# Turning two groups of the third norm through VectorE blocks and GpSimd's DMA instead of TensorE

## What was changed

In the third norm's groups 4 and 6 the turn into channels x tokens leaves TensorE and ScalarE. VectorE turns each group in 32x32 blocks with four instructions (in its unit 8 or 10), and GpSimd, as the last thing of its unit 8 or 10, issues four DMAs that write the blocks to DRAM, waits for them, and issues four DMAs that read them back into xT. The logits and the shared gate of units 12 and 14 wait for these reads. Three smaller edits go with it: the squares of the third norm's group 0 are taken in unit 3 and not in unit 4, and GpSimd's root for it no longer stands behind its turn of the state; on TensorE the first expert tile of units 3 and 4 is issued earlier in the unit; and the turn of group 3 of the first norm comes after a block of the FFT and not inside it.

```diff
--- before.py
+++ after.py
@@ -174,7 +174,9 @@
 TURN_SLOT = {3: (6, 7)}
 NEXT_TURN = {2: (4, 5)}
 LATE = GROUPS + 2
-SPLIT = 3
+BLOCKWISE = (4, 6)
+BLOCK = 32
+EARLY_TILE = (3, 4)
 
 
 def channel_turns():
@@ -185,7 +187,7 @@
             order.append((1, k))
         if 0 <= n - 2 < GROUPS:
             order.append((2, n - 2))
-        if 0 <= n - 4 < GROUPS:
+        if 0 <= n - 4 < GROUPS and n - 4 not in BLOCKWISE:
             order.append((3, n - 4))
         for k in TURN_SLOT.get(n, ()):
             order.append((1, k))
@@ -319,6 +321,7 @@
 
         idle_rows = xT[GROUPS - 1][:, 0:P]
         last_y = [ps[4], ps[5]]
+        block_rows = [t_spec[:, TILES * i:TILES * (i + 1), :] for i in range(2)]
         last_sum, last_square = xT[0][:, 0:P + 1], xT[1][:, 0:P + 1]
 
         def routed_ps(n):
@@ -334,6 +337,7 @@
         r_key, r_rest = route_ps[:, 0:2 * LOGITS], route_ps[:, 2 * LOGITS:4 * LOGITS]
         r_gateT = route_ps[:, 4 * LOGITS:4 * LOGITS + P]
 
+        turned_rows = nc.dram_tensor("turned_rows", (len(BLOCKWISE), P, GROUP), F32).ap()
         gates = nc.dram_tensor("gates", (ROUTES, 2 * EXPERTS * TILES, P), F32).ap()
 
         x_loaded = [[sem(f"x_loaded{h}_{n}") for n in range(len(X_PARTS))] for h in range(2)]
@@ -367,6 +371,7 @@
         driven, scanned, turned, subbed = sem("driven"), sem("scanned"), sem("turned"), sem("subbed")
         z_ready, z_added = sem("z_ready"), sem("z_added")
         last_squared, last_normed = sem("last_squared"), sem("last_normed")
+        blocks_turned, blocks_written, moved = sem("blocks_turned"), sem("blocks_written"), [sem(f"moved{m}") for m in BLOCKWISE]
         meant3, squared3, pool_ve3, pool_rs3, normed3 = sem("meant3"), sem("squared3"), sem("pool_ve3"), sem("pool_rs3"), sem("normed3")
         stored = sem("stored")
 
@@ -584,10 +589,18 @@
                     last_ = nc.tensor.transpose(to_tok3[:, t * P:(t + 1) * P], zT[m % 2][:, t * P:(t + 1) * P], ident[:])
                 last_.then_inc(z_ready, 1)
 
+            def have_channels(n):
+
+                if n - GROUPS in BLOCKWISE:
+                    pe.wait_ge(moved[BLOCKWISE.index(n % GROUPS)], 16 * STRIPS)
+                else:
+                    pe.wait_ge(ch_copied, x_turn(n))
+
             def logits(r):
 
                 l = r // BATCH
-                pe.wait_ge(ch_copied, x_turn(2 * r + 1))
+                have_channels(2 * r)
+                have_channels(2 * r + 1)
                 if r == 1:
                     pe.wait_ge(logits_kept, 1)
                 elif r:
@@ -625,7 +638,7 @@
             def shared_gate(n):
 
                 l = n // GROUPS
-                pe.wait_ge(ch_copied, x_turn(n))
+                have_channels(n)
                 if n == 0:
                     pe.wait_ge(z_kept, 12)
                 else:
@@ -681,7 +694,13 @@
                                stop=(e == EXPERTS - 1))
                 return last_
 
-            def experts(n, between):
+            def expert_tile(n, t):
+
+                last_ = tile_rows(y_ps[n % 2], n, t)
+                if t == TILES - 1:
+                    last_.then_inc(y_ready, 1)
+
+            def first_expert_tile(n):
 
                 l = n // GROUPS
                 pe.wait_ge(centred, (l + 1) * (1 + EXPERTS))
@@ -692,10 +711,13 @@
                 if n == 1:
                     pe.wait_ge(z_kept, 24)
                 pe.wait_ge(h_done, 2 * n + 1)
+                expert_tile(n, 0)
+
+            def other_expert_tiles(n, between):
+
                 for t in range(TILES):
-                    last_ = tile_rows(y_ps[n % 2], n, t)
-                    if t == TILES - 1:
-                        last_.then_inc(y_ready, 1)
+                    if t:
+                        expert_tile(n, t)
                     for act_between in between.get(t, ()):
                         act_between()
 
@@ -728,13 +750,18 @@
                 else:
                     if 0 <= n - 2 < GROUPS:
                         channels(2, n - 2)
+                    if n == EARLY_TILE[1]:
+                        first_expert_tile(n)
                     if n - 1 in ROUTE_SLOT:
                         turn_logits(ROUTES_OF[ROUTE_SLOT[n - 1]][0])
                     if 2 <= n + 1 < UNITS:
-                        hidden_routed(n + 1)
+                        routed_gate(n + 1)
+                        if n == EARLY_TILE[0]:
+                            first_expert_tile(n)
+                        routed_up(n + 1)
                 if 0 <= n - 3 < GROUPS:
                     between[2 if n == 3 else 1].append(lambda: tokens3(n - 3))
-                if 0 <= n - 4 < GROUPS:
+                if 0 <= n - 4 < GROUPS and n - 4 not in BLOCKWISE:
                     between[1].append(lambda: channels(3, n - 4))
                 if n - 1 in ROUTE_SLOT and n not in NEXT_TURN:
                     between[1 if n - 2 < GROUPS else 2].append(lambda: turn_gates(ROUTE_SLOT[n - 1]))
@@ -746,7 +773,9 @@
                 if n == LAST:
                     last_experts()
                 else:
-                    experts(n, between)
+                    if n not in EARLY_TILE:
+                        first_expert_tile(n)
+                    other_expert_tiles(n, between)
 
             def keep_running(count):
 
@@ -795,9 +824,9 @@
 
                 channels(1, 2)
                 logits(0)
-                channels(1, 3)
 
             transform_block(1, "f", 4, second_turns)
+            channels(1, 3)
             turn_logits(0)
             logits(1)
             transform_block(1, "i", 0, lambda: turn_logits(1))
@@ -1042,7 +1071,6 @@
                         copy_gates(ROUTE_SLOT[n - 2])
                     if n == LATE + 1:
                         means3(n - 4)
-                    if n in (SPLIT + 1, LATE + 1):
                         squares3(n - 4)
                     if 0 <= n - 2 < GROUPS:
                         copy_channels(2, n - 2)
@@ -1078,8 +1106,7 @@
                     copy_channels(1, k)
                 if 0 <= n - 3 < GROUPS and n != LATE:
                     means3(n - 3)
-                    if n != SPLIT:
-                        squares3(n - 3)
+                    squares3(n - 3)
 
             make_forward(0)
             keep_filter(0)
@@ -1322,6 +1349,19 @@
                     pool.wait_ge(z_ready, m - 1)
                 tt(zT[m % 2], drive[0][m % 2], drive[1][m % 2], SUB).then_inc(subbed, 1)
 
+            def move_blocks(m):
+
+                turn = BLOCKWISE.index(m)
+                pool.wait_ge(blocks_turned, turn + 1)
+                whole = turned_rows[turn].rearrange("(j c) (i q) -> i c j q", c=BLOCK, i=STRIPS)
+                for i in range(STRIPS):
+                    pool.dma_start(whole[i], block_rows[turn][BLOCK * i:BLOCK * (i + 1)]).then_inc(blocks_written, 16)
+                pool.wait_ge(blocks_written, 16 * STRIPS * (turn + 1))
+                for i in range(STRIPS):
+                    target = xT[m][:].rearrange("c (t i s) -> c i t s", t=TILES, s=BLOCK)[:, i]
+                    source = turned_rows[turn][:, P * i:P * (i + 1)].rearrange("c (t s) -> c t s", s=BLOCK)
+                    pool.dma_start(target, source).then_inc(moved[turn], 16)
+
             def slot(n):
 
                 if n in NEXT_TURN:
@@ -1339,14 +1379,12 @@
                     factor_sums(0)
                 if 0 <= n - 2 < GROUPS:
                     drive_state(n - 2)
-                if n == SPLIT:
-                    turn_state(n - 2)
-                    root3(n - 3)
-                    return
                 if 0 <= n - 3 < GROUPS:
                     root3(n - 3)
                 if 0 <= n - 2 < GROUPS:
                     turn_state(n - 2)
+                if n - 4 in BLOCKWISE:
+                    move_blocks(n - 4)
 
             decay()
             for j in range(4):
@@ -1717,6 +1755,14 @@
                 dve.wait_ge(z_ready, m + 1)
                 tt(tiles(to_tok3[:]), tiles(to_tok3[:]), home(m), ADD).then_inc(z_added, 1)
 
+            def turn_blocks(m):
+
+                dve.wait_ge(normed3, m + 1)
+                rows = block_rows[BLOCKWISE.index(m)].rearrange("p j (t s) -> p t j s", s=BLOCK)
+                for t in range(TILES):
+                    last_ = nc.vector.transpose(rows[:, t], home(m, t, 1).rearrange("p t (j s) -> p (t j) s", s=BLOCK))
+                last_.then_inc(blocks_turned, 1)
+
             def scan(m):
 
                 lo, hi = m % 2 * GROUP, (m % 2 + 1) * GROUP
@@ -1754,6 +1800,8 @@
                     moments1(ln1_piece(NEXT_TURN[n + 1][0]))
                 if 0 <= n - 3 < GROUPS:
                     between[2 if n - 1 in ROUTE_SLOT else 7] = lambda: add_tokens(n - 3)
+                if n - 4 in BLOCKWISE:
+                    turn_blocks(n - 4)
                 if 2 <= n + 1 < UNITS:
                     scale_rows(n + 1, between)
                 if 0 <= n - 2 < GROUPS:
```

## The computation

```python
x = L0_attn_x
x = _layernorm(x + _L0_attn_ref(x, L0_attn_t))            # irfft(rfft(x) * rfft(t))
x = _layernorm(x + _L0_ffn_ref(x, ...))                   # experts
x = _layernorm(x + _L1_attn_ref(x, phazor, ...))          # recurrence over the 1024 tokens
x = _layernorm(x + _L1_ffn_ref(x, ...))                   # experts

# an expert layer, S = 4096 tokens, C = H = 128, 8 experts, 2 chosen for each token
shared_out = _swiglu(fx @ w_shared_in) @ w_shared_out
probs = softmax(fx @ w_gate + gate_bias)
top_val, top_idx = top_k(probs, 2)                        # wdense: chosen probabilities, 0 elsewhere
hid = _swiglu(fx @ w1_shared)
routed_out = sum over e of wdense[:, e:e + 1] * (hid @ w2[e])
```

## The kernel as it stood

| | us |
|---|---|
| median of 3 runs | 277.86 (276.91 to 278.5) |
| the profiled execution | 277.53 |
| its span | 275.6 |
| TensorE (PE) busy | 268.0, 97% |
| VectorE (DVE) busy | 222.8, 81% |
| ScalarE (ACT) busy | 172.4, 63% |
| GpSimd (POOL) busy | 161.7, 59% |
| granted TensorE clock | 0.999 of full speed |

### One profiled run, no edit

How to read it: one execution, slowest core, us unless ns; L and a number is a source line. 1 busy time by engine, 2 the same in 40 slices (tenths; PEclk the granted TensorE clock), 3 DMA queues, 4 the chain that set the end, 5 groups by cost and what they waited for, 6 DMA issues and landing times.

```text
span 275.6 us, 5375 instructions
## 1 busy us (share of the span) xinstructions
PE 268.0 (97%) x1819; PEld 223.7 (81%) x1819; DVE 222.8 (81%) x479; ACT 172.4 (63%) x611; POOL 161.7 (59%) x238
## 2 busy tenths in 40 slices
PE   8999999999999999998999999999999999999993
PEld 8999888686779685967787879797969696977993
DVE  4999999999976959899968999689968575965812
ACT  2439467657538879676947795689667766441332
POOL 4989966694899774755794679557963120110112
PEclk9999999999999999999999999999999999999999
DMA  6980000006994000950094049105910692089102
GB/s 218 398 236 21 1 2 0 0 2 208 419 427 178 0 2 5 371 240 1 8 416 194 2 147 421 49 0 194 419 45 0 225 393 76 8 372 313 40 4 72
DMA packets 15162, 42.23 MB, mean 153 GB/s; under 512 B 1824, under 2 KB 9632, under 8 KB 11296
## 3 DMA queue, kind: packets, MB, share of 16 engines
q1 hardware_dynamic: 14848, 41.83, 39.7%
q10 hardware_dynamic: 288, 0.07, 0.1%
HBM read 39.53 MB, written 2.36 MB: 152 GB/s over the span
## 4 chain that ended last, share of the span: by engine, by line
PE 35%; issue 29%; POOL 27%; DVE 5%; ACT 2%; POOLq 0%; DVEq 0%
PE ps L547 14%; PE ps L680 6%; POOL rs L1278 5%; POOL rs L1299 4%; POOL second L1318 4%; POOL second L1319 4%; POOL second L1323 3%; POOL second L1311 3%; PE ps L622 3%; PE ps L557 3%; PE ps L754 3%; POOL second L1312 2%; PE ps L504 2%; DVE second L1731 2%; PE ps L575 1%
## 5 line engine op out<-in xcount | busy, mean ns | idle before, releaser
L680 PE MATMUL ps<-w_out,third 128*128 128x128 f32 x704 | 89.1, 275 | 0.0
L680 PEld LDWEIGHTS ps<-w_out,third 128*128 128x128 f32 x704 | 83.8, 192 | 0.0
L1681 DVE TENSOR_TENSOR third<-ps,first 128x512 f32<-128x512 f32 x88 | 54.2, 682 | 3.6 <-DMA first<-gates 3.3
L919 ACT ACTIVATE first<-ps 128x512 f32<-128x512 f32 x32 | 19.2, 600 | 21.7 <-PE ps L622 12.4
L1274 POOL TENSOR_TENSOR ve<-ssq,eps 128x4 f32<-128x4 f32 x15 | 3.0, 200 | 50.1 <-ACT xy L951 49.9
L622 PE MATMUL ps<-xT,w_sin 128*128 128x512 f32 (+1 forms) x76 | 31.1, 533 | 0.0
L680 PE MATMUL ps<-w_out,second 128*128 128x128 f32 x192 | 26.7, 275 | 0.0
L676 PEld LDWEIGHTS ps<-w_out,first 128*128 128x128 f32 x128 | 20.5, 191 | 6.7 <-issue 6.7
L676 PE MATMUL ps<-w_out,first 128*128 128x128 f32 x128 | 24.7, 275 | 0.0
L680 PEld LDWEIGHTS ps<-w_out,second 128*128 128x128 f32 x192 | 24.0, 192 | 0.0
L959 ACT ACTIVATE xy<-ps,rs 128x128 f32<-128x128 f32 x60 | 17.1, 371 | 9.4 <-POOL rs L1278 9.4
(11 more groups left out here) (252 smaller groups left out, 609.6 us busy)
## 6 DMA issues: line engine op xcount, KB each, us to landing
first<-gates SPq DMA_DIRECT2D x30, 1024.0 KB, 8.7
first<-gates SPq DMA_DIRECT2D x4, 512.0 KB, 5.2
out<-xy SPq DMA_DIRECT2D x7, 256.0 KB, 4.2
xy<-in_L_attn_x SPq DMA_DIRECT2D x2, 512.0 KB, 6.7
w_out<-in_L_ffn_w SPq DMA_DIRECT2D x2, 512.0 KB
third<-in_inv SPq DMA_DIRECT2D x1, 896.0 KB, 8.1
xy<-in_L_attn_x SPq DMA_DIRECT2D x2, 384.0 KB, 7.4
third<-in_fwd SPq DMA_DIRECT2D x2, 256.0 KB, 4.5
```

Of the source, the lines that this page charges most:

```text
L680: last_ = mm(target[:, at], hs[(EXPERTS * n + e) % 16][:, at], w_out[l][:, 1 + e], start=False, stop=(e == EXPERTS - 1))
L919: run(sil[kind], gate_ps[:], ACT.Silu).then_inc(silu_done, 1)
L1681: tt(hs[(EXPERTS * n + e) % 16], rows[:], wbc[n % 2][:, e], MUL).then_inc(scaled, 1)
```

## Measured

New time over old: 1.0549, so slower.

| | before | after |
|---|---|---|
| median, us | 277.51 | 292.71 (292.24 to 294.85) |
| ratio | 1 | 1.0549, 95% interval 1.0521 to 1.0577 |
| span of the profiled execution, us | 275.6 | 291.0 |
| TensorE busy, us | 268.0 | 270.7 |
| mean granted TensorE clock | 0.999 | 0.979 |

(The median before now takes in a fourth execution, of 277.17 us, hence 277.51 and not 277.86.) The change costs 15.2 us. TensorE is 2.7 us longer busy although it has eight transposes fewer, and 12.7 us longer idle.

The account below looks back on a forecast made before the run. TensorE was taken to bound the kernel. Stalls of about 4 and 3 us less a gain of 2.6 us made 4.4 us lost, or 282 us; the prediction was 281.5 us, between 275 and 290 us.

Parts of the forecast that it names:

- stalls of 4 and 3 us: Units 8 and 10: GpSimd's root, ScalarE and the next logits wait behind the moves, about 4 us for group 4, 3 us for group 6.
- a gain of 2.6 us: TensorE: 1.2 us from eight transposes fewer, most of group 0's 1.1 us wait, perhaps 0.3 us from earlier expert tiles.
- the second stall: Group 6's move in unit 10: a stall of about 3 us was forecast.
- TensorE bounds: Whole kernel: TensorE is busy for 97% of the span, with a largest single wait in the units of 1.1 us.
- the length of a move: GpSimd's DRAM round trip in units 8 and 10: estimated at 9 to 10 us, where each move has 6.2 us.
- the least sum: Least time expected for one move: issues and landings of 1.9 + 1.8 + 1.9 + 1.8 = 7.4 us.
- GpSimd's hold: GpSimd's next norm root, before at 196.1 us, waits behind the whole move, with ScalarE and the next logits behind it.
- The strongest way to the other side: Moves land within their 6.2 us, TensorE never waits, 2.6 us stays: 275.3 us; faster by over 0.5% had chance 0.36.

## Afterwards

### Why the prediction was right in direction and wrong in size

**The main cause.** The kernel became 15.2 us slower (277.5 to 292.7 us) because the rows of groups 4 and 6 now make a round trip through DRAM, issued as the last thing of GpSimd's unit: write, landing, read, landing. It takes 10.4 and 14.0 us from the first issue, where TensorE reaches the logits that need the rows 6.2 and 6.4 us after it. TensorE waits 4.24 and 7.56 us for the rows, and at 1.2 GHz behind the waits it loses another 1.7 and 1.9 us. With the turns in blocks kept and only the moves and the waits for them left out (two units then compute with old rows), the kernel took 277.69 us, as fast as the kernel before measured beside it (277.81 us).

The forecast was stalls of 4 and 3 us less a gain of 2.6 us, 4.4 us lost. In the two traces it was waits of 4.24 and 7.56 us and another 3.6 us behind them, with no gain to set against them: 15.4 us of the spans. So three terms failed: the second stall was 4.6 us too small, the clock's 3.6 us were not in the sum, and the gain of 2.6 us did not come.

**Right: TensorE bounds, and the moves end on it.** The prediction took the starts of the moves and the times of need from the trace before (195.8 and 202.0 us; 221.1 and 227.4 us). After the change they were 196.0 and 202.2 us, and 226.8 and 233.2 us.

**Wrong: the length of a move.** It was put at 9 to 10 us, from four issues of 1.9 us, a landing of 1.8 us, the same again, and something for small pieces and traffic. The issues were 2.3 to 2.5 us for four writes and 3.0 us for four reads. The eight issues of a move thus cost 1.5 to 1.7 us more than the 3.8 us of the sum. The landing of the read was as forecast, 1.9 and 1.8 us behind its last issue. The term that was mis-sized most is the landing of the write: GpSimd waited 3.06 us for it in unit 8 and 6.87 us in unit 10, beyond its issues, where the sum had 1.8 us, from a write to DRAM of 32 KB. In unit 10 the writes went out at 226.8 us into the middle of 4 MB of gates, with the DMA engines full until 234 us; in unit 8 they went out at 196.0 us, with the engines full only until about 200 us. Each time GpSimd could go on only 1 to 2 us after the engines had emptied. The prediction named this traffic, but gave both moves the same 9 to 10 us. The trace of the kernel before already set them apart: its DMA engines were full until about 200 us in unit 8, but in unit 10 until 229 us (share 0.53 from 228 to 230 us), which is later than the 227.4 us at which the rows were needed. The stall for group 4 came out right (4 us forecast, 4.24 us measured), partly by luck, as the allowance of 1.6 to 2.6 us over the least sum covered issues and a landing of the write that were each longer; that for group 6 did not (3 us forecast, 7.56 us measured).

The Trainium skill, page "DMA: Bandwidth & Descriptors", section "Anatomy of one DMA — SWDGE (gpsimd) path", gives about 2.0 us of fixed time for one DMA from GpSimd, most of it the receipt of the write. The trace is near it for the reads, which landed 2.4 to 2.6 us after their issue with little other traffic, and differs for the writes beside the gates' loads, which took 3.0 to 7.1 us.

**Left out: the clock.** The sum had no term for it. Behind the wait of 4.24 us the granted clock was 0.72 and 0.71 of full speed in two windows of 3 us, and behind the wait of 7.56 us 0.50 and 0.68; mostly at the lower level, 1.2 GHz, four matmuls of the shared gate took 3.50 us instead of 1.98 us. That made 1.7 and 1.9 us. With 18 and 33 matmuls of no use in the two waits the clock stayed at 1.00 and these four took 1.98 us again; the kernel took 290.92 us, a ratio of 1.047 to the kernel before where the change alone has 1.055.

**Right, and stronger than was said: GpSimd's hold.** The prediction named it as a cost beside the rows: the next norm's root waits behind the move, with ScalarE and the logits behind it. It adds little to the late rows, but it is a second chain that ends in nearly the same place: the root came at 204.9 us instead of 196.1 us in unit 8, and ScalarE stood idle 7.09 us for it and 10.46 us for the one in unit 10. With GpSimd issuing and waiting as in the change but TensorE not waiting for the rows, the kernel took 294.0 us, not less than 292.7 us: TensorE waited 11.5 us for ScalarE's bias of the logits instead of 11.8 us for the rows. With the DMAs issued by SyncE and GpSimd free, it took 291.4 us: TensorE still waited 3.15 and 6.53 us for the rows. Either chain alone costs 13.5 us or more against the kernel before; with both gone, which here means no moves at all, the kernel is back at 277.7 us.

**Wrong: the gain.** 2.6 us were forecast. The three small edits alone gave 0.4 us (277.41 against 277.81 us). The wait of 1.1 us for the first third norm only shrank to 0.9 us: GpSimd had the factors 4 us sooner, but the expert tile put ahead of the routed gate delayed ScalarE's gate function, and its table load, exponential and norm stand behind that. The eight transposes off TensorE were 1.2 us in the sum, by the busy time of all 96; but behind four of them, busy for 0.60 us, the next matmul starts 0.43 us after their start, so they gave 0.43 us for each group, about 0.9 us in all, and with group 4 gone TensorE then waited 1.03 us for ScalarE, behind VectorE's four turns of 0.88 us. Edits and turns together were no faster than the kernel before (277.69 us).

**The strongest way to the other side,** quick moves that keep the whole gain at 275.3 us, was closed twice: the moves were not quick, and with no moves at all the time was 277.7 us.

What stays open: whether the moves would be hidden if the writes were issued in GpSimd's idle time ahead of the gates' loads and only the reads at the end of the unit. It was not tried; by the run without moves (277.69 us, against 277.41 us for the small edits alone) even moves that cost nothing would gain nothing.

### What to carry to other kernels

Price a round trip through DRAM by the landings that are seen beside the traffic of its own stretch, not by one that ran alone, and add each time how long the issuing engine's program stands still for it. When a late transfer has two consumers (the engine that reads it, and the engine whose program waits to issue its second half), remove one wait in thought: if the other ends at the same place, taking the first away brings little or nothing. Work taken from the busiest engine brings time only if the next releaser in line is not pushed back; the run that does the idea with its costs left out shows that directly.

### What the runs showed of the hardware

- 64 KB writes of the same form, SBUF to DRAM, eight in each of the two kernels: median 5.0 us to landing from GpSimd's queue (3.0 to 7.1 us), 9.9 us (9.4 to 10.6 us) from SyncE's queue behind its own 4 MB of loads. The Trainium skill, "DMA: Bandwidth & Descriptors", section "SWDGE vs HWDGE vs iDMA", says that the two kinds of issue feed different internal queues of a DMA engine, which takes turns between them. The shorter landings from GpSimd's queue would fit this, but they were issued 4 to 5 us later beside the same loads, and from either queue the last write landed only 1 to 2 us after the DMA engines had emptied; no run here separates the two.
- One DMA issue of this form held GpSimd for about 0.55 us (a write in pieces of 512 bytes) or 0.75 us (a read in pieces of 128 bytes), against 0.54 and 0.51 us on SyncE.
- Behind an idle time of 4.2 us on TensorE, four matmuls took 3.50 us instead of 1.98 us. The granted clock was down to 0.50 there. A longer wait of 7.56 us cost hardly more behind it (1.9 us against 1.7 us).
- VectorE's turn of a 128x128 float32 tile in 32x32 blocks took 269 ns, four of them 0.88 us in a row. Putting the blocks of a group in place through DRAM took 10.4 and 14.0 us.
